# The steps of a gated two-layer block in a new order on all engines: the mixer's second half, the keeps, the router, the masks and the tail

**Profile.** One profiled execution on the slowest core, in us unless ns is written; L12 is line 12 of the kernel. 1 busy time (PEld: TensorE's weight loads), 2 busy tenths in 40 slices (PEclk: granted clock), 3 DMA queues, 4 the chain that ended last, 5 costly groups with the idle time before them and its releaser, 6 DMA issues.

```text
span 225.7 us, 4801 instructions
## 1 busy us (share of the span) xinstructions
PE 214.5 (95%) x1688; PEld 208.0 (92%) x1688; DVE 174.6 (77%) x440; ACT 104.9 (46%) x219; POOL 109.4 (48%) x138
## 2 busy tenths in 40 slices
PE   7899899797999999999999999999999999999796
PEld 7798898697899999999999999999999999997696
DVE  4569999999979898678989735985538845786985
ACT  2411359684241453446254724436834454725652
POOL 3579952698049945422261489562034322324430
PEclk9999999999699999999999999999999999999999
DMA  5599865000031211821002013000410110001011
GB/s 183 137 331 279 265 181 177 3 3 0 1 138 42 69 29 56 283 92 47 28 0 76 22 46 92 6 23 2 143 46 7 50 64 4 0 0 49 0 48 51
DMA packets 18809, 17.33 MB, mean 77 GB/s; under 512 B 3808, under 2 KB 16736, under 8 KB 18784
## 3 DMA queue, kind: packets, MB, share of 16 engines
q1 hardware_dynamic: 16528, 16.83, 24.4%
q10 hardware_dynamic: 2256, 0.18, 0.9%
HBM read 15.90 MB, written 1.11 MB: 75 GB/s over the span
## 4 chain that ended last, share of the span: by engine, by line
PE 55%; DVE 20%; POOL 11%; issue 9%; ACT 2%; DMA 1%; SPq 0%; DVEq 0%; POOLq 0%; ACTq 0%
PE bank L908 18%; PE bank L929 8%; PE bank L742 5%; PE bank L985 4%; PE bank L969 4%; PE bank L913 3%; POOL tern_tmp L1578 3%; POOL val L1586 3%; PE bank L789 3%; DVE xn L1276 2%; PE bank L791 2%; PE bank L790 2%; DVE stats L1236 2%; DVE prod L1297 2%; DVE prod L1302 2%
## 5 line engine op out<-in xcount | busy, mean ns | idle before, releaser
L908 PE MATMUL bank<-xt,w_split 128*128 128x256 f32 x528 | 75.9, 284 | 0.1
L908 PEld LDWEIGHTS bank<-xt,w_split 128*128 128x128 f32 x528 | 69.5, 192 | 0.3 <-ACT soft_t L994 0.3
L1586 POOL TENSOR_TENSOR val<-val,share 128x512 f32<-128x512 f32 (+1 forms) x24 | 30.2, 1269 | 35.0 <-ACT val L1149 35.0
L929 PE MATMUL bank<-d_split,a_t 128*128 128x256 f32 x264 | 35.1, 285 | 0.0
L929 PEld LDWEIGHTS bank<-d_split,a_t 128*128 128x128 f32 x264 | 32.9, 192 | 0.1
L1623 POOL TENSOR_TENSOR fold<-prod 128x512 f32<-128x512 f32 x16 | 20.8, 1299 | 17.6 <-DVE att L1316 16.0
L994 ACT ACTIVATE a_t<-val 128x512 fp32r<-128x512 f32 (+1 forms) x24 | 14.2, 592 | 26.8 <-DVE val L1453 19.7
L913 PE MATMUL bank<-soft_t,m_stack 128*128 128x256 f32 x96 | 25.9, 283 | 0.0
L1149 ACT ACTIVATE val<-bank 128x512 f32<-128x512 f32 (+1 forms) x24 | 13.4, 562 | 23.0 <-PE bank L913 16.5
L1458 DVE TENSOR_TENSOR a_t<-val,a_t 128x512 fp32r<-128x512 f32 (+1 forms) x24 | 17.8, 745 | 7.2 <-ACT a_t L994 6.9
L627 POOL TENSOR_TENSOR kv<-ctx_ext 128x640 f32<-128x640 f32 x15 | 19.4, 1305 | 3.2 <-ACT ctx_ext L994 2.0
(11 more groups left out here) (166 smaller groups left out, 433.8 us busy)
## 6 DMA issues: line engine op xcount, KB each, us to landing
toe<-lag_rows SPq DMA_DIRECT2D x3, 512.0 KB, 9.1
share<-share_rows SPq DMA_DIRECT2D x16, 96.0 KB, 2.9
ring<-in_down_p SPq DMA_DIRECT2D x2, 704.0 KB, 5.1
ctx<-in_ctx_rows SPq DMA_DIRECT2D x2, 512.0 KB, 5.0
ring<-in_gate_p SPq DMA_DIRECT2D x2, 512.0 KB, 6.7
ring<-in_up_p SPq DMA_DIRECT2D x2, 512.0 KB, 6.4
share<-share_rows SPq DMA_DIRECT2D x8, 128.0 KB, 3.1
share<-share_rows SPq DMA_DIRECT2D x4, 224.0 KB, 2.8
```

The source lines that it names most:

```text
L908: pe.matmul(dst, w_split[:, w, kt, pb, t * P:(t + 1) * P], xt[half][:, kt, pa, cols], start=i + kt + pa + pb == 0, stop=False)
L929: last = pe.matmul(psum(("sum", r))[:, k * L:(k + 1) * L], a_t[:, n % 2, pa, here], d_split[:, t, pb, :], start=t + k + j == 0, stop=t == ...
L1586: pool.tensor_tensor(here, here, share[:, k, 0:w, :], ALU.mult).then_inc(shared, 1)
```

**Old kernel.**

| what | value |
|---|---|
| time, median of 3 runs | 226.64 us (226.64 to 227.57) |
| the profiled execution | 227.44 us, span 225.7 us |
| TensorE (PE) busy | 214.5 us, 95% |
| VectorE (DVE) busy | 174.6 us, 77% |
| ScalarE (ACT) busy | 104.9 us, 46% |
| GpSimd (POOL) busy | 109.4 us, 48% |
| chain of work that ended last | PE 55%, DVE 20%, POOL 11%, issue 9% |

**Computes.**

```python
x = x + tanh(g_xattn[0]) * mixer(ctx, ctx, layernorm(x), kernel, D, 8)   # kv = outer product of 8 x 8 in each of 16 heads,
                                                                         # causal convolution of length 256, dotted with q
x = x + tanh(g_ffn[0]) * experts(layernorm(x), ...)                      # top 8 of 64, 8 groups, gate, up, silu, down (176 wide)
x = x + tanh(g_xattn[1]) * attention(layernorm(x), ctx, mask)            # softmax over 128 context rows
x = x + tanh(g_ffn[1]) * ternary_mlp(layernorm(x), w_fc, w_proj)         # squared relu, 640 wide
```

**Patch.** Only `TIMES` changes, and with it the order of the list. Every engine gets the same instructions in another order. The core of the diff, old positions and then new ones:

```diff
--- before.py
+++ after.py
@@ -73,50 +73,50 @@
 TIMES = {
...
-    "mix1": [61, 62, 71, 86, 94, 95],
-    "kv0": [15, 26, 32, 44, 45],
-    "conv0": [13, 14, 17, 18, 22, 24, 25, 28, 33, 34, 43, 49, 52, 53, 56, 60],
-    "fold0": [16, 21, 27, 35, 41, 50, 54, 68],
-    "fold1": [102, 120, 130, 134, 148, 154, 164, 166],
...
-    "att0": [78, 84],
-    "kv1": [82, 83, 99, 117, 126, 128, 136, 144],
-    "conv1": [100, 101, 103, 106, 107, 110, 121, 125, 132, 133, 140, 153, 155, 156, 158, 159],
...
-    "mask": [205],
-    "ternary": [189, 207, 229, 233, 237, 243, 245, 254, 255, 256, 259, 279, 291, 294],
...
-    "keeps": [12, 29, 46, 115, 397, 398],
-    "router0": [87, 98, 105, 108, 111, 118, 119, 123, 124, 135],
...
-    "unit0": [211, 215, 222, 232, 251, 257, 258, 262, 269, 297, 309, 314, 324],
...
-    "unit2": [320, 322, 323, 329, 337, 341, 343, 344, 349, 365, 371, 375, 382],
-    "unit3": [357, 358, 361, 363, 366, 368, 369, 370, 374, 379, 384, 387, 395],
-    "unit4": [359, 362, 364, 367, 372, 378, 380, 381, 383, 389, 391, 393, 396],
...
...
+    "mix1": [58, 59, 69, 78, 93, 94],
+    "kv0": [22, 24, 25, 43, 51],
+    "conv0": [12, 13, 14, 15, 20, 21, 30, 31, 36, 37, 38, 41, 46, 50, 56, 61],
+    "fold0": [16, 18, 23, 32, 45, 53, 57, 62],
+    "fold1": [102, 114, 130, 132, 141, 153, 163, 168],
...
+    "att0": [84, 86],
+    "kv1": [60, 81, 82, 100, 122, 127, 135, 147],
+    "conv1": [98, 99, 101, 106, 107, 113, 115, 126, 133, 134, 140, 149, 150, 152, 157, 158],
...
+    "mask": [198],
+    "ternary": [199, 203, 222, 223, 228, 250, 251, 280, 281, 283, 284, 290, 295, 296],
...
+    "keeps": [40, 116, 117, 118, 397, 398],
+    "router0": [87, 97, 104, 108, 111, 119, 120, 124, 125, 138],
...
+    "unit0": [196, 197, 204, 224, 230, 242, 244, 262, 269, 300, 301, 305, 329],
...
+    "unit2": [312, 314, 323, 325, 332, 334, 335, 341, 350, 370, 374, 377, 387],
+    "unit3": [357, 358, 361, 363, 365, 367, 368, 369, 373, 381, 383, 384, 395],
+    "unit4": [359, 362, 364, 366, 372, 375, 376, 378, 386, 389, 390, 393, 396],
...
```

More of the change, by code:

```diff
@@ L75 @@
 TIMES = {
[L76 to L80, removed]
[12 rows of a table removed]
-    "mask": [205],
-    "ternary": [189, 207, 229, 233, 237, 243, 245, 254, 255, 256, 259, 279, 291, 294],
[L95 to L104, removed]
-    "keeps": [12, 29, 46, 115, 397, 398],
[14 rows of a table removed]
+    "weights": [19, 26, 27, 28, 34, 35, 47, 49, 52, 55, 63, 64, 65, 66, 67, 71, 73, 76, 80, 90, 91, 92, 103, 105, 112,
+        121, 123],
+    "lows": [68, 72, 74, 79, 85, 89, 95, 96],
+    "consts": [83],
+    "onehot": [77],
[12 rows of a table added]
+    "mask": [198],
+    "ternary": [199, 203, 222, 223, 228, 250, 251, 280, 281, 283, 284, 290, 295, 296],
+    "gates": [142, 143, 144, 169, 174, 182, 200, 202, 208, 218, 219, 237, 252, 254, 258, 264, 270, 273, 307, 310, 311,
+        322, 333, 347],
+    "ups": [145, 146, 162, 170, 175, 187, 201, 207, 215, 229, 236, 245, 253, 255, 266, 278, 285, 286, 313, 315, 320,
+        338, 340, 351],
+    "highs": [154, 156, 166, 177, 184, 189, 209, 213, 221, 239, 240, 248, 260, 261, 268, 287, 297, 302, 316, 317, 326,
+        344, 346, 354],
+    "act_lows": [155, 160, 176, 178, 186, 190, 211, 214, 232, 241, 247, 249, 263, 265, 272, 288, 298, 303, 318, 327,
+        328, 345, 348, 355],
+    "downs": [165, 171, 183, 188, 191, 195, 220, 227, 238, 246, 256, 257, 267, 277, 279, 299, 308, 309, 324, 339, 343,
+        352, 353, 356],
+    "keeps": [40, 116, 117, 118, 397, 398],
[14 rows of a table added]
 }
```

**Effect.** New time over old: 1.013, so slower.

| | before | after |
|---|---|---|
| time, median | 227.05 us (226.64 to 227.57) | 230.22 us (228.44 to 231.23) |
| profiled execution, span | 225.7 us | 228.5 us |
| TensorE busy | 214.5 us | 215.0 us |
| VectorE busy | 174.6 us | 172.6 us |
| GpSimd busy | 109.4 us | 111.4 us |

The new order takes 1.013 times as long, 95% interval 1.009 to 1.017: slower, outside the range. No engine has noticeably more work; most of the added time is waiting.

What follows compares the result with a forecast made beforehand. VectorE was taken to bound the kernel early, full TensorE from about 65 us to the last twenty. 1.64 + 1.21 + 1.36 = 4.2 us, half counted: 226.6 - 2.1 = 224.5 us, range 221.8 to 227.6.

Steps and rivals of the forecast that it cites:

- The rival: Middle: masks, ternary sums and first cross norm burst on VectorE; TensorE idles 1.64 us twice, 3.3 us lost, 227.9 us; slower 0.22.
- the gain in the first part: Before TensorE is full: its idle time and low clock could be won, 4.2 us together, of which 2.1 us was counted.
- 1.64 us for the norm: Norm mix 1: TensorE's 1.64 us wait was expected to go, with the norm started before the two attention updates.
- 1.21 us for the chosen experts: Unit 0: TensorE's 1.21 us wait for the chosen experts would be covered by three keeps standing together ahead of it.
- 1.36 us for a fallen clock: After unit 0's chosen-experts wait: clock at 0.82 then 0.50 lost 1.36 us; without the wait it should hold.
- counted half: First part: of 4.2 us, 2.1 us was counted, since VectorE surely saves only the slowed norm, 1.8 us at most.
- VectorE sets this stage: Before TensorE is full: VectorE sets the pace, 9.71 us busy of 10 from 40 us on, TensorE idling 1.64 us.
- the hoped 1.46: Norm mix 1 on VectorE: four rows at 0.365 us each instead of 3.24 us, saving 1.8 us at most.

**Why the prediction was wrong.**

**The main cause.** The change made the kernel slower, 230.22 against 227.05 us, because the stage in which TensorE is full lost time that nothing could give back, while the stage in which waits were removed paid nothing. With the old first part and only the rest of the order new the kernel took 228.67 against 226.72 us, 1.007 of the time; with only the first part new it took 226.70 us, 1.0006. In the traces the middle, from the split of unit 0's routes to the ternary layer's unit 1, grew from 138.91 to 140.41 us, and the only named waits in it are two, 0.99 us together, at the transposes of the chosen experts of units 2 and 3. The granted clock adds to it. Among executions at the full clock the old order took 226.62 us (median of 30), the order with only the rest new 228.57 us (of four), the whole new order 228.44 us (one): 1.8 us of the 3.17. The remainder goes with the clock, which was below 1.00 in seven of eight executions of the new order and in 21 of 51 of the old one. The sum behind the forecast put nothing in for losses in the middle; it left them to a rival.

**How that wait comes about.** The kernel after, around those transposes: first the logits (TensorE) and the choice (VectorE), the products of GpSimd between them, then the wait:

```profile
110.80 0.42 DVE L1394 TENSOR_REDUCE rt<-bank 128x128 f32<-128x256 f32 x1 [0.52 <-PE bank L866]
...
111.20 0.36 PE L866 MATMUL bank<-router_t,xt 128*128 128x64 f32 x2
...
115.91 1.30 POOL L1586 TENSOR_TENSOR val<-val,share 128x512 f32<-128x512 f32 x1 [4.06 <-ACT val L1149]
...
116.44 0.92 DVE L1413 TENSOR_TENSOR rt<-rt 128x128 f32<-128x128 f32 x1
...
117.50 1.28 POOL L1586 TENSOR_TENSOR val<-val,share 128x512 f32<-128x512 f32 x1 [0.29 <-ACT val L1149]
...
117.78 1.14 DVE L1405 TENSOR_TENSOR rt<-rt,rsum 128x128 f32<-128x128 f32 x1
...
119.86 0.29 DVE L1413 TENSOR_TENSOR rt<-rt 128x128 f32<-128x128 f32 x1
...
120.37 0.38 PE L742 MATMUL bank<-ident,rt 128*64 128x128 f32 x2 [0.81 <-DVE tern L1352]
...
120.93 0.38 PE L742 MATMUL bank<-ident,rt 128*64 128x128 f32 x2 [0.18 <-DVE tern L1352]
```

The kernel before, the same steps:

```profile
102.50 0.35 PE L866 MATMUL bank<-router_t,xt 128*128 128x64 f32 x2
...
108.21 0.29 DVE L1413 TENSOR_TENSOR rt<-rt 128x128 f32<-128x128 f32 x1
...
116.69 0.60 PE L742 MATMUL bank<-ident,rt 128*64 128x128 f32 x4
```

Before, VectorE was done with both choices at 108.50 us and TensorE came for them at 116.69: 8.2 us of slack, with 13.8 us of matmuls between the last logits and the transposes. In the new order 8.0 us of matmuls lie between (111.56 to 119.56), while VectorE's chain from the first reading of the logits to the last choice takes 9.35 us (110.80 to 120.15). The transposes take the banks of the ternary sums, and VectorE empties those only after the second choice, so TensorE stands until 120.37. The first two of these transposes turn unit 2's choice, which VectorE had ready at 117.36: what they wait for is the bank. By an estimate from these rows, with a free bank they would have gone at 119.56 without a wait and only the next two would have waited, until unit 3's choice at 120.15; that was not run. The chain is longer than before (6.4 us) because activations of the experts now lie inside it and because two of its operations took 0.92 and 1.14 us instead of 0.29, each beside a product of GpSimd.

The Trainium skill, "SBUF — State Buffer", section "SBUF: two separate sides", says that VectorE and GpSimd share a pair of ports as an exclusive lock, which an operation of VectorE with two inputs in SBUF and one of GpSimd that reads SBUF contend for: whoever starts first holds it for the whole instruction. This trace agrees: the two slow operations, each with two inputs in SBUF, end 0.15 us (117.36 against 117.21) and 0.14 us (118.92 against 118.78) behind the product that ran beside them. By these rows the blocking adds 0.63 + 0.85 = 1.48 us to the chain, more than the 0.99 us of the stall; without it the stall would by this estimate be gone. That wasn't tried by a run.

**The rival had the place right and the cause wrong.** I named stalls of TensorE in the middle as the strongest way to a slower kernel, 227.9 us (its own terms, 226.6 + 3.3 - 2.1, give 227.8), and blamed a burst on VectorE of masks, ternary sums and a norm. I priced the stalls at 3.3 us; the middle grew by 1.50 us. With the sums cut to 32 of 1,280 columns VectorE idled 1.96 us ahead of the logits and the stall stayed 0.80 + 0.17 us. The start of the chain is set by TensorE's late logits, not by VectorE's load. Nor did moving the waiting transposes help: with them behind the next matmuls 0.68 us came back as a wait for a softmax and the middle stayed at 140.30 us. That logits and transposes lie too close is read from the two traces and fits both failures; putting the logits back alone was not run. In 0.56 us of the middle's growth the same matmuls cover more time. With only the first part new, and the old order behind it, the middle already took 139.25 us instead of 138.91, so about 0.3 us come from the first part; the remainder I can't place.

**The step that failed first: the gain in the first part.** The prediction summed TensorE's waits there, 1.64 us for the norm, 1.21 us for the chosen experts, and 1.36 us for a fallen clock, 4.2 us, and counted half. With the first part alone new the gain was nil. Four reasons, each with its number:

- VectorE sets this stage, as the prediction said, and it was full: from 30 us to the end of the first part it was busy 32.70 of 33.89 us in the old order. At most 1.19 us could come from its idle time, whatever TensorE waited for. Its busy time did not shrink either: up to the end of the first part, with the clock held in both, it was 54.28 us in the old order and 54.36 in the new. The norm beside GpSimd's products got shorter, 3.24 to 2.40 us instead of the hoped 1.46, since its first row still ran beside a product (1.43 us); the one-hot step, now just ahead of the norm, ran beside the other and took 1.19 us instead of 0.25. The wait of 1.64 us became one of 1.18 us for the update behind the norm: the waited-for step changed, not the pace.
- The wait for the chosen experts was covered, not saved. It shrank from 1.21 to 0.49 us because ten more matmuls that nobody reads stand ahead of it (14 in 1.72 us, before 4 in 0.61). The transposes came 4.61 us after the last logits of that router, before 4.30, so the 1.21 us of the sum were no gain.
- The 1.36 us for the clock were not in the time from which they were taken off. The 226.6 us are a time of the old order with the clock held (30 of 51 executions, 226.15 to 226.82 us); the profiled execution whose rows gave the 1.36 us took 227.44. In a profiled execution with the old first part in which the clock held, the first part ended at 62.46 us instead of 63.89; the new first part with a held clock ended at 62.66 to 62.94. At the same clock the new first part is not earlier at all.
- The new order moves up the transposes of gate weights, which I had left out though they stand in the reordered list. Timeline, before and then after, the same six transposes of the third gate load:

```profile
22.62 0.87 PE L742 MATMUL bank<-ident,ring 128*128 128x128 f32 x6 [0.25 <-DMA ring<-in_gate_p]
```

```profile
22.93 0.87 PE L742 MATMUL bank<-ident,ring 128*128 128x128 f32 x6 [2.56 <-DMA ring<-in_gate_p]
```

The load lands at nearly the same time (issued at 12.31 us before and 12.63 after, 10.26 us to landing in both); TensorE merely comes for it at 20.37 instead of 22.37 us, and all steps behind stand. VectorE, which sets the pace, starved: 7.22 us busy of the ten from 20 us on, against 9.93 before. With these transposes moved back behind other steps, and nothing else undone, the kernel took 228.03 us and the first part ended at 62.36 us, against 62.66 and 62.94 with the wait and a held clock. So the wait itself costs 0.3 to 0.6 us, and without it the new first part is still only 0.1 us ahead of the old one; the larger loss, to 64.78 us, came with the fall of the clock behind the wait.

**The clock moved, it did not go.** Behind the idle 2.56 us the granted clock fell to 0.50 of full speed, 1.2 of 2.4 GHz, at 24 to 26 us, and the first part ended at 64.78 us. In other executions with 1.71 and 1.98 us of idleness at the same place it held 1.00 and the first part ended at 62.66 and 62.94. Behind the chosen experts of unit 0, where the prediction wanted the clock to hold, it did hold, at 1.00 from 56 to 60 us. Filling the wait with matmuls whose results nobody reads took the time from 229.51 to 228.67 us, and four of seven executions kept the full clock where none of four had. The Trainium skill, "TensorE: Matmul & The Clock Gate", Part 1 (the HAM clock gate), says that the throttled clock is the default and that activity releases it; the trace agrees in that the clock fell only behind idle stretches.

**The tail was not in the sum at all.** The softmax of unit 3 now comes before a `hidden` of 1.19 us that used to cover the wait for it, and TensorE waits 1.02 us until 210.45 us. A wait of 0.60 us for its transposed result, a few steps further on, is gone in return. With only the tail new the tail took 23.3 instead of 22.9 us and the time could not be told from the old one (1.0023, interval 0.9994 to 1.0052), though at the full clock alone it was 227.15 against 226.68 us. When the clock falls behind this wait too, as it did in a second profiled execution of the new order, the tail takes 24.2 us.

**What stays open.** By the medians of all executions the two halves cost 0 and 1.95 us, together 3.17. At the full clock they add up: 226.53 us with only the first part new, 228.57 with only the rest, 228.44 with both, the last a single execution. In the two profiled executions of the whole order the clock fell behind one of the new waits, once in front and once in the tail; where it falls in the other executions wasn't measured. That late logits and slow operations make the stall of the middle is read from the traces and not shown by a run that undoes them.

**What to carry to other kernels.**

- In a stage where one engine is full, add up that engine's idle time first, and the time by which its instructions are stretched beside another engine: a reordering can gain no more than that there, however long the others wait for it. Take off a loss by the clock only from a time that contains it. Where TensorE was busy 138.69 of 138.91 us, every changed distance is a risk and needs the same look as the stage that is to be sped up.
- For each pair of steps that a reordering moves, compare the work that lies between them on the waiting engine (here 8.0 us, 13.8 before) with the length of the chain on the other engine (9.35 us, with instructions stretched beside GpSimd's products), and compare each step that uses a load with the time at which that load lands.
- When a wait for a bank or an engine is taken away, ask who ends next: here the waits for the norm and for the sums' banks each turned into another wait within three microseconds. A wait filled with matmuls that nobody reads can keep the clock up, but the step behind it comes no sooner.

**What the hardware showed that I had not expected.**

- Behind idle stretches of TensorE at the same place the clock fell in one execution (2.56 us idle) and held in others (1.71, 1.98 us); in the tail it fell behind a wait of 1.03 us in one execution and held behind waits of 1.02 and 1.03 us in two others. The length of the wait alone does not tell.
- A 128x128 operation of VectorE took 0.92 and 1.14 us instead of 0.29 beside a product of GpSimd of 1.3 us, whereas a norm of four rows took 2.40 us beside two such products and 3.24 in the old order, when it began 0.07 us after them instead of 1.23. A one-hot step of 64x64 took 1.19 us beside such a product and 0.25 us without.
- The third gate load, of 384 KB, took 10.26 us from issue to landing, against a median of 6.9 us for the other two, of 512 KB each.
